# Two attention layers on one core: the order of copies and weight splits in the lead-in

## What was changed

ScalarE and VectorE each walk through one list of steps, in which a step is a projection to copy out, a weight to split, or both. The order was a0, d, a1, q, a2, k, a3, v, p, with ScalarE's wait for the later weights ahead of all of it. It is now a0, a1, d, a2, q, a3, k, v, p, and the wait stands ahead of d. The instructions themselves and TensorE's program are the same.

```diff
+LEAD_IN = [("a0", None), ("a1", None), (None, "d"), ("a2", "q"), ("a3", "k"), (None, "v"), (None, "p")]
...
 # ScalarE
             x_part_high(0, 0)
             x_part_high(0, 1)
-            act.wait_ge(later_loaded, 16)
-            for name, w in zip(FIRST_A, LATER_WEIGHTS):
-                a_high(plan_first_a, name)
-                weight_high(w)
-            weight_high(LATER_WEIGHTS[-1])
+            for name, w in LEAD_IN:
+                if name is not None:
+                    a_high(plan_first_a, name)
+                if w == LATER_WEIGHTS[0]:
+                    act.wait_ge(later_loaded, 16)
+                if w is not None:
+                    weight_high(w)
...
 # VectorE
             x_part_low(0, 0)
             x_part_low(0, 1)
-            for n, (name, w) in enumerate(zip(FIRST_A, LATER_WEIGHTS)):
-                a_low(plan_first_a, name, KT + n + 1)
-                weight_low(w)
-            weight_low(LATER_WEIGHTS[-1])
+            for name, w in LEAD_IN:
+                if name is not None:
+                    a_low(plan_first_a, name, KT + FIRST_A.index(name) + 1)
+                if w is not None:
+                    weight_low(w)
```

## The program it belongs to

```python
def layer0(x, Wb, Wc, Wd, gamma):          # x: (4, 256, 1024)
    Bm = einsum('oc,bcn->bon', Wb, x)
    Cm = einsum('oc,bcn->bon', Wc, x)
    Dm = einsum('oc,bcn->bon', Wd, x)
    S = softmax(einsum('bcn,bcm->bnm', Bm, Cm), axis=-1)
    return gamma * einsum('bcm,bnm->bcn', Dm, S) + x

def layer1(x, gamma, beta, wq, bq, wk, bk, wv, bv, wp, bp):
    hn = group_norm(x, gamma, beta)        # 32 groups
    q, k, v = (einsum('oc,bcn->bon', w, hn) + b for w, b in ((wq, bq), (wk, bk), (wv, bv)))
    attn = softmax(einsum('bhdq,bhdk->bhqk', q, k) * 64 ** -0.5, axis=-1)   # 4 heads of 64
    out = einsum('bhqk,bhdk->bhdq', attn, v)
    return x + einsum('oc,bcn->bon', wp, out) + bp
```

## Baseline

| What | Value |
|---|---|
| Median of 3 runs | 713.91 us (713.75 to 716.0) |
| The profiled execution: its own time | 714.32 us |
| The profiled execution: its span | 712.5 us |
| TensorE (PE) busy | 699.5 us, 98% |
| VectorE (DVE) busy | 537.1 us, 75% |
| ScalarE (ACT) busy | 455.2 us, 64% |
| GpSimd (POOL) busy | 229.9 us, 32% |
| Granted TensorE clock | 0.999 of full speed |
| Share of the chain that ended last: PE, DVE, ACT, DMA | 89%, 4%, 3%, 1% |
| DMA w_later, from issue to landing | 10.4 us |

### One profiled run, no edit

The page is one execution under the profiler, slowest core; times in us unless marked ns, Lnnn a source line. Parts: engine busy times, 40 slices in busy tenths (PEclk is TensorE's granted clock), DMA queues, the critical chain, the costliest instruction groups (busy, mean ns, idle before and its releaser), DMA issues.

```text
span 712.5 us, 11954 instructions
## 1 busy us (share of the span) xinstructions
PE 699.5 (98%) x3924; PEld 594.3 (83%) x3924; DVE 537.1 (75%) x878; ACT 455.2 (64%) x820; POOL 229.9 (32%) x214
## 2 busy tenths in 40 slices
PE   7999999999999999999999999999999999999997
PEld 6888888888888887877888887887987888888886
DVE  4665365456547728899888889888889988889996
ACT  4552254145226516789777779777779877778874
POOL 0120021012013303366332356423346523334431
PEclk9999999999999999999999999999999999999999
DMA  8000310040030175500257300165401145501001
GB/s 275 6 2 30 96 51 15 29 132 0 32 128 17 46 177 128 153 1 1 75 133 172 95 31 30 48 160 133 134 15 44 30 122 127 136 16 45 1 31 59
DMA packets 29100, 52.72 MB, mean 74 GB/s; under 512 B 3456, under 2 KB 5760, under 8 KB 29056
## 3 DMA queue, kind: packets, MB, share of 16 engines
q1 hardware_dynamic: 29056, 52.19, 26.6%
HBM read 18.62 MB, written 8.39 MB: 38 GB/s over the span
## 4 chain that ended last, share of the span: by engine, by line
PE 89%; DVE 4%; ACT 3%; issue 2%; DMA 1%; SPq 0%; ACTq 0%; DVEq 0%
PE acc L1096 45%; PE scores L1096 26%; PE trans L1130 18%; DVE negmax L778 1%; DMA w_later<-in_wlater 1%; ACT prob L585 1%; DVE pt_lo L796 1%; ACT pt_hi L595 1%; DVE o_sum L999 0%; ACT h_hi L643 0%; DVE gn_sqdev L832 0%; SPq L385 0%; ACT o_sum L699 0%; SPq L380 0%; DVE rsum L783 0%
## 5 line engine op out<-in xcount | busy, mean ns | idle before, releaser
L505 POOL TENSOR_SCALAR prob<-prob,rsum 128x1024 f32<-128x1024 f32 x159 | 179.7, 1130 | 467.6 <-DVE rsum L783 467.6
L595 ACT ACTIVATE pt_hi<-trans 128x512 fp32r<-128x512 f32 x320 | 175.0, 595 | 129.6 <-PE trans L1130 127.0
L778 DVE TENSOR_REDUCE negmax<-scores 128x1 f32<-128x1024 f32 x160 | 194.2, 1214 | 45.5 <-PE scores L1096 44.1
L796 DVE TENSOR_TENSOR pt_lo<-trans,pt_hi 128x512 fp32r<-128x512 f32 x320 | 204.5, 680 | 10.1 <-ACT pt_hi L595 9.7
L585 ACT ACTIVATE prob<-scores,negmax 128x1024 f32<-128x1024 f32 x160 | 179.2, 1120 | 30.2 <-DVE negmax L778 28.7
L1130 PEld LDWEIGHTS trans<-ident,prob 128*128 128x128 f32 x1280 | 146.9, 140 | 31.5 <-DVE pt_lo L796 5.3
L1130 PE MATMUL trans<-ident,prob 128*128 128x128 f32 x1280 | 168.8, 274 | 3.3 <-DVE pt_lo L796 2.6
L1096 PE MATMUL scores<-k_st,q_st 128*128 128x512 f32 x512 | 137.7, 391 | 0.0
L1096 PEld LDWEIGHTS scores<-k_st,q_st 128*128 128x128 f32 x512 | 95.9, 188 | 20.8 <-ACT prob L585 0.2
L1096 PE MATMUL acc<-pt_hi,v_st 128*128 128x512 f32 (+1 forms) x264 | 106.8, 407 | 0.6 <-DVE pt_lo L796 0.6
L1096 PE MATMUL acc<-pt_lo,v_st 128*128 128x512 f32 (+1 forms) x264 | 101.0, 385 | 0.0
(11 more groups left out here) (121 smaller groups left out, 890.9 us busy)
## 6 DMA issues: line engine op xcount, KB each, us to landing
k_st<-qk SPq DMA_DIRECT2D x64, 256.0 KB, 4.7
q_st<-qk SPq DMA_DIRECT2D x64, 128.0 KB, 2.4
x_raw<-in_x SPq DMA_DIRECT2D x8, 512.0 KB, 7.0
y_out<-in_x SPq DMA_DIRECT2D x16, 256.0 KB, 3.8
y_scratch<-y_out SPq DMA_DIRECT2D x16, 256.0 KB, 2.0
y_in<-y_scratch SPq DMA_DIRECT2D x4, 1024.0 KB, 7.6
y_res<-y_scratch SPq DMA_DIRECT2D x16, 256.0 KB, 3.6
out<-y_res SPq DMA_DIRECT2D x16, 256.0 KB, 2.1
```

The costliest lines, as they stand in the source:

```text
L505: nc.gpsimd.tensor_scalar(p, p, rsum[:, t % 2:t % 2 + 1], 1.0, ALU.mult, ALU.mult)\
L595: nc.scalar.activation(pt_block(pt_hi, (t // 4) % 2, t, h), trans[:, h, :].rearrange("p (j n) -> p j n", n=P), ACT.Copy).then_inc(pt_high, 1)
L778: nc.vector.tensor_reduce(negmax[:, t % 2:t % 2 + 1], scores[:, t % 2, :], AX_X, ALU.max, negate=True).then_inc(max_ready, 1)
L796: nc.vector.tensor_tensor(pt_block(pt_lo, slot, t, h), trans[:, h, :].rearrange("p (j n) -> p j n", n=P), pt_block(pt_hi, slot, t, h).bitc ...
```

## Measured

About level: a run takes 0.26% less time than it did.

The changed kernel took 712.23 us (median of 8 runs, 711.66 to 712.87) against 713.88 us for the kernel before on the same chip (median of 8, 713.66 to 716.0). The ratio is 0.9974, with a 95% interval of 0.9965 to 0.9983: 1.65 us, or 0.23%, faster (713.88 - 712.23). It was profiled in an execution of 712.75 us, with a span of 710.9 us.

The account below looks back on a forecast made before the run. The prediction took the lead-in to be bound by TensorE waiting for a PSUM bank, held up by ScalarE's wait for the later weights. 713.91 - 2.06 = 711.85, with 0.05 for a colder a2, gave 711.9 us, range 711.2 to 713.1.

Parts of the forecast that it names:

- That TensorE loses its time there by waiting, not by working: Lead-in: TensorE waits for a PSUM bank for a2 and resumes at 15.48 us, 2.18 us late.
- That the copies start at the end of a0, and no second gap opens: Lead-in: ScalarE copies a0 from 11.95 us; a1's difference is done at about 14.65 us, before a3 at about 14.88 us.
- That the weight splits, now squeezed behind a2 and a3, do no harm: After the lead-in: VectorE reaches the first row maximum at about 19.7 us, its scores at 19.16 us; that is slack.
- That the gain reaches the end whole: Rest of the kernel: no work is removed and TensorE's waits on other engines shift along, so all 2.06 us remain.
- The rival: Transposes: the shifted rhythm of VectorE and ScalarE adds 5 us of waits, ending at 716.5 us; slower was given 0.04.
- The size of the gain, 15.48 - 13.42 = 2.06 us: Lead-in: a2 starts on TensorE at 13.42 us instead of 15.48 us, 2.06 us earlier.
- The 0.05 us added for a colder start of a2: Start of a2 on TensorE: an allowance of 0.05 us on top of 711.85 us.
- Faster by over 0.3%: Whole kernel: a time beyond the 0.3% bound of 711.77 us, chance 0.43.
- within 0.3%: Whole kernel: a time within 0.3% of the kernel before, chance 0.53; the forecast gain was 0.28%.

## Review

### Why the prediction was right, and where its size was off

The main cause: ScalarE no longer waits for the later weights' DMA ahead of its first two copies out of PSUM, and TensorE, which needs the banks that they free, goes on that much sooner. With the new order of steps kept and the wait alone put back in front, the kernel took 714.07 us, a ratio of 0.9995 (0.9984 to 1.0007) to the kernel before; with the wait moved it took 712.23 us, a ratio of 0.9974 (0.9965 to 0.9983).

- **That TensorE loses its time there by waiting, not by working.** Right. In the kernel before, a0 was done at 11.91 us and ScalarE came to it at 14.01 us, released by the DMA. Six more warm-up matmuls (matmuls of the identity, whose result nobody reads) ahead of a0, in that kernel, moved the start of a0 by 1.34 us and left the kernel's time at 713.7 us, a ratio of 0.9991 (0.9979 to 1.0002).
- **That the copies start at the end of a0, and no second gap opens.** Right. After the change the copy of a0 is released by TensorE, at 12.30 us and 11.86 us in two traces, and the first scores start 4.30 us and 4.31 us behind it, as they did in the kernel before (4.29 us). In both kernels 1.47 us of this are the way from that copy to a2 (12.30 to 13.77 us, 14.01 to 15.48 us), through ScalarE's and VectorE's copies. Twelve more warm-up matmuls now cost 2.02 us (714.44 against 712.42 us on one chip). Both copies had to come ahead of the wait: with a0 alone ahead of it, and a1 behind the split of d too, the scores came 5.25 us behind the copy, with 0.7 us of TensorE waiting for a1's bank, and the kernel took 713.42 us.
- **That the weight splits, now squeezed behind a2 and a3, do no harm.** Right. VectorE came to the first row maximum at 19.91 us (19.7 us was forecast), and no wait of TensorE on another engine in the rest of the program grew by more than 0.1 us in total.
- **That the gain reaches the end whole.** Right but for 0.11 us: 1.70 us at the first scores became 1.59 us at the last ones of layer 1. The rival, by which the transposes would wait 5 us longer, did not come: they waited 2.7 us against 2.6 us. (Its 716.5 us was also added up wrongly, as 711.85 + 5 is 716.85.)
- **The size of the gain, 15.48 - 13.42 = 2.06 us.** This is the term that was mis-sized: 1.65 us was measured, and a2 started at 13.77 us in the trace after. The prediction took both ends of the wait from a single execution, as if they were fixed. Neither is. In the four traces in which ScalarE sat idle until the later weights landed (the kernel before, the new order with the wait back in front, the wait behind a0 only, and the kernel before with six more warm-up matmuls), they landed between 12.67 and 13.99 us, and the execution that the prediction read was the latest of them. It had itself taken 714.32 us, 0.44 us above the median of 713.88 us, and the prediction took its wait off a median: off its own time, 2.06 us would have left 712.26 us, by estimate, which is near the measured median. And a0 ended at 12.27 us in the trace after, not at 11.91 us. A second trace of the changed kernel had the copy of a0 at 11.86 us, the first scores at 16.17 us, 2.13 us earlier than before, and its last matmul at 706.43 us against 708.73 us, 2.30 us earlier. There the forecast size was met on TensorE, but its span was still 711.0 us, as 4.57 us passed from that matmul's start to the end, where the other seven traces have 3.74 to 3.81 us.
- **The 0.05 us added for a colder start of a2.** No run shows this term: from the start of a2 to the first scores TensorE took 2.82 us before and 2.83 us after.
- **Faster by over 0.3% was given 0.43 and within 0.3% 0.53.** The measured 0.26% by the ratio fell on the second side, and the measured 712.23 us, against a forecast of 711.9 us, lies inside its range of 711.2 to 713.1 us.

Why a0 ended later in the first trace after can be read from TensorE's own pace. These are the rows of the view of stretches for 7 to 8 us, of before and of the first and second trace after (the columns are busy time and number of instructions of PE, PEld, DVE, ACT and POOL, then the granted clock, the DMA share and GB/s):

```profile
7.00:8.00 1.00, 1.00 (x11) 1.00 (x10) 0.00 (x0) 0.39 (x1) 0.00 (x0) 1.00 0.89 323
```

```profile
7.00:8.00 1.00, 1.00 (x7) 1.00 (x7) 0.00 (x0) 0.00 (x0) 0.00 (x0) 1.00 1.03 315
```

```profile
7.00:8.00 1.00, 1.00 (x10) 1.00 (x10) 0.00 (x0) 0.26 (x1) 0.00 (x0) 1.00 1.04 364
```

TensorE was busy all the time in each, but got through 7 instructions in the slow one and 10 or 11 in the others. In the first trace after, the matmuls that make wbc follow each other every 0.21 us until 7.95 us, and every 0.12 us from there:

```profile
7.10 0.41 PE L1102 MATMUL acc<-wc_lo,wb_hi 128*128 128x256 f32 x1
7.31 0.41 PE L1102 MATMUL acc<-wc_hi,wb_hi 128*128 128x256 f32 x1
...
8.33 0.28 PE L1102 MATMUL acc<-wc_hi,wb_hi 128*128 128x256 f32 x1
8.45 0.28 PE L1102 MATMUL acc<-wc_hi,wb_lo 128*128 128x256 f32 x1
```

In the kernel before they follow each other every 0.12 us from the second on, so the second batch of warm-up matmuls began at 8.10 us there and at 8.69 us here. 256 columns in 0.21 us are the 1.2 GHz level, and the shorter steps the 2.4 GHz level with a small fixed part, by estimate from those rows. The Trainium skill ("TensorE: Matmul & The Clock Gate", Part 1, on the clock gate) says that TensorE starts at 1.2 GHz and that the moment at which it rises to 2.4 GHz differs between runs of the same kernel; the traces agree, although the granted clock in these rows reads 1.00 at either pace. While the DMA wait stood behind this work, a slow start of TensorE had the 2.10 us between a0's end at 11.91 us and its copy at 14.01 us to disappear in. Now it moves the copy. The second batch began 0.59 us later (8.69 - 8.10), but a0 ended only 0.36 us later (12.27 - 11.91), since in the kernel before another load held a0 up. The first half of the image, issued at 2.06 us, landed 6.7 us later, and ScalarE began to round it only then, at 8.81 us. That is 0.51 us behind the start of its last copy of wbc (8.30 us), against 0.28 us in the trace after (8.88 to 9.16 us), where the half had landed before. No run isolated the two; this is inferred from the rows.

### What to carry to other kernels

Where an engine drains PSUM and also prepares data that a DMA brings, its program order joins the two: put the wait for the DMA, and the work on the data it brings, behind the copies that another engine is about to need, for both buffers and not only for the first. The Trainium skill ("DMA: Bandwidth & Descriptors", Rules for kernel authors) advises to issue a DMA early and to wait on its semaphore late; this case agrees: the wait moved behind two copies was worth 1.65 us, and the same order of steps with the wait in front nothing that could be measured. When a gain is read off as the length of one wait, take both of its ends from several executions: here the landing moved by 1.3 us between four traces (12.67 to 13.99 us) and the end of a0 by 0.4 us between two (12.27 and 11.83 us). If there is only one trace, take the wait off that execution's own time, and not off the median.

### What was not expected of the hardware

- The load of the later weights, 1280 KB, took 9.1 to 10.6 us from issue to landing in eight traces, though the loads ahead of it were the same in all.
- TensorE's faster pace came in before its first matmul of real data (6.57 to 6.92 us) in five of the eight traces and later, at up to 7.95 us, in the other three, with the same instructions ahead of it and, in the rows above, a granted clock of 1.00 at either pace.
- The time from ScalarE's first copy to the first scores was 4.29 to 4.32 us in seven of the eight traces, whatever had released the copy. The eighth is the one with a0 alone ahead of the wait, where a1's bank came late (5.25 us).
- The end of the program varies as well: from the start of the last matmul to the end of the span it was 3.74 to 3.81 us in seven traces and 4.57 us in one, the second of the changed kernel, with the same instructions.
